# Reordering the first stage of a two-layer transformer kernel: scales, first keys, weight requests

### What is the reference?

```python
ln_out = _ln(hidden_states, ln_w, ln_b)      # hidden_states = _layernorm(x)
def _fp8_linear_pertensor(x, wq, w_scale, in_scale):
    xq = _div_clamp_fp8(x, in_scale)         # x / in_scale, clipped, rounded to fp8
    return einsum('bsi,oi->bso', xq * in_scale, wq) * w_scale
q  = _ln(_fp8_linear_pertensor(ln_out, wq, wq_scale, q_in_scale), qln_w, qln_b)     # per head
k  = _ln(_fp8_linear_pertensor(ln_out, wk, wk_scale, k_in_scale), kln_w, kln_b)
v  = _fp8_linear_pertensor(ln_out, wv, wv_scale, v_in_scale)
qx = _ln(_fp8_linear_pertensor(ln_out, wqx, wqx_scale, qx_in_scale), qxln_w, qxln_b)
kx, vx = split(einsum('bsi,oi->bso', cond, w_kv_x), 2)                              # the context
kx = _ln(kx, kxln_w, kxln_b)
out = concat(_gqa(q, k, v), _gqa(qx, kx, vx))    # 16 heads, 8 groups; then fp8 and wproj
```

### What does the change do?

The scales of the inputs get a function and a semaphore of their own (`input_scales`), and the other parameters are worked out later, behind the variances of the keys. The half of the first high part that VectorE makes gets a semaphore. The first half of the keys is summed in another order: for each row tile both high parts first, then both low parts, with a wait for the low parts between them. SyncE asks for the context's key weights only when the first keys' weights have landed.

```diff
@@ sync
         sp.dma_start(ctxT[:].rearrange("p t a s -> p (t a s)"), P["ctxT"]).then_inc(ctx_in, 16)
+
+        sp.wait_ge(w_k0_in, 16)
         context_in(0, w_kx_in)
@@ scalar
         def first_queries_out():
+            act.wait_ge(scales_ready, 1)
             act.wait_ge(qT_done, 1)
...
         input_scaled(1)
-        act.wait_ge(scales_ready, 1)
+        act.wait_ge(in_scales_ready, 1)
         input_high(0)
@@ vector
+        def input_scales():
+            for kind in range(4):
+                last = nc.vector.tensor_scalar(in_scale[:, kind, :], vin[:, :, 2 + kind], sca[:, kind:kind + 1],
+                                               FP8_SHIFT, ALU.mult, ALU.mult)
+            last.then_inc(in_scales_ready, 1)
+
         def parameters():
-            for kind in range(4):
-                tick(nc.vector.tensor_scalar(in_scale[:, kind, :], vin[:, :, 2 + kind], sca[:, kind:kind + 1], FP8_SHIFT,
-                                             ALU.mult, ALU.mult))
             tick(nc.vector.tensor_scalar(inv_smooth[:], smooth, FP8_SHIFT, None, ALU.mult))
             tick(nc.vector.tensor_scalar(out_scale[:], sca[:, 4:5], sca[:, 5:6], FP8_SHIFT, ALU.mult, ALU.mult))
             settle()
             tick(nc.vector.reciprocal(inv_smooth[:], inv_smooth[:]))
-            for kind in range(2):
-                tick(nc.vector.tensor_scalar(q_affine[:, kind, :], vec[:, 4 * kind:4 * kind + 2], HEAD_SCALE, None,
-                                             ALU.mult))
-            settle()
-            nc.vector.tensor_copy(in_scale[:, 0, 0:1], in_scale[:, 0, 0:1]).then_inc(scales_ready, 1)
+            tick(nc.vector.tensor_scalar(q_affine[:, 0, :], vec[:, 0:2], HEAD_SCALE, None, ALU.mult))
+            settle()
+            nc.vector.tensor_scalar(q_affine[:, 1, :], vec[:, 4:6], HEAD_SCALE, None, ALU.mult
+                                    ).then_inc(scales_ready, 1)
...
         def first_input_high():
             dve.wait_ge(xq_ready, 1)
+            dve.wait_ge(in_scales_ready, 1)
             kind, kt = KINDS[0], 1
-            tick(nc.vector.tensor_scalar(xs_hi[:, kind, kt, :], xq[:, 0, kt, :], in_scale[:, kind, kt:kt + 1], None,
-                                         ALU.mult))
+            nc.vector.tensor_scalar(xs_hi[:, kind, kt, :], xq[:, 0, kt, :], in_scale[:, kind, kt:kt + 1], None,
+                                    ALU.mult).then_inc(xs_half_ready, 1)
...
             if i == 0:
-                settle()
+                dve.wait_ge(xs_half_ready, 1)
...
         def first_queries_out():
+            dve.wait_ge(scales_ready, 1)
             dve.wait_ge(qT_done, 2)
...
         normalised()
-        parameters()
+        input_scales()
         first_input_scaled()
...
         key_variances(0)
+        parameters()
         first_query_statistics(0)
@@ tensor
+        def first_keys():
+            pe.wait_ge(w_k0_in, 16)
+            pe.wait_ge(xs_hi_ready, 1)
+            pe.wait_ge(xs_half_ready, 1)
+            for t in range(TT):
+                for n, part in enumerate((xs_hi, xs_lo)):
+                    if n:
+                        pe.wait_ge(xs_ready, 1)
+                    for kt in range(KT):
+                        last = nc.tensor.matmul(ps[:, K_BANKS[0][t]], part[:, K_IN, kt, t * 128:(t + 1) * 128],
+                                                w_kv[:, 0, 0, kt], start=kt + n == 0, stop=kt + n == KT)
+                last.then_inc(k_done, 1)
...
-        def keys(half):
-            pe.wait_ge((w_k0_in, w_k1_in)[half], 16)
-            pe.wait_ge(xs_ready, KINDS.index(K_IN) + 1)
-            for t in range(TT):
-                linear(ps[:, K_BANKS[half][t]], K_IN, t, w_kv[:, 0, half], k_done)
+        def second_keys():
+            pe.wait_ge(w_k1_in, 16)
+            for t in range(TT):
+                linear(ps[:, K_BANKS[1][t]], K_IN, t, w_kv[:, 0, 1], k_done)
...
-        keys(0)
+        first_keys()
         queries(0)
-        keys(1)
+        second_keys()
         context_keys()
```

More of the change, by code:

```diff
@@ L163, in attention_layer0 @@
     (params_in, ctx_in, w_kx_in, w_vx_in, w_k0_in, w_k1_in, w_v0_in, w_v1_in, w_out_in, x_in, consts_ready,
-     scales_ready, exp_warmed, blocks_zeroed) = semaphores(
+     scales_ready, in_scales_ready, xs_half_ready, exp_warmed, blocks_zeroed) = semaphores(
         "params_in ctx_in w_kx_in w_vx_in w_k0_in w_k1_in w_v0_in w_v1_in w_out_in x_in consts_ready scales_ready "
+        "in_scales_ready xs_half_ready "
         "exp_warmed blocks_zeroed")
```

### What did one profiled run look like?

One profiled execution on the slowest core, in us unless ns is written; L12 is line 12 of the kernel. 1 busy time (PEld: TensorE's weight loads), 2 busy tenths in 40 slices (PEclk: granted clock), 3 DMA queues, 4 the chain that ended last, 5 costly groups with the idle time before them and its releaser, 6 DMA issues.

```text
span 177.4 us, 3521 instructions; the slowest of 8 cores (176.4 to 177.4 us)
## 1 busy us (share of the span) xinstructions
PE 159.7 (90%) x1096; PEld 140.0 (79%) x1096; DVE 139.8 (79%) x526; ACT 109.8 (62%) x334; POOL 53.6 (30%) x87
## 2 busy tenths in 40 slices
PE   4987969999999999999999998989999999898770
PEld 4966548579999999989988886989899977597660
DVE  1997887966988879999999898577997769578461
ACT  3293494679898976788896978544555654531410
POOL 7903435273852450805335000020041102000500
PEclk9999999999999999999999999999999999999999
DMA  4989999999996999600000000000000000000001
GB/s 92 205 240 364 325 326 208 163 163 274 320 134 210 334 312 288 232 4 0 2 0 4 0 0 2 4 0 2 0 4 0 0 0 4 0 0 4 0 2 61
DMA packets 6343, 18.99 MB, mean 107 GB/s; under 512 B 1772, under 2 KB 3380, under 8 KB 5812
## 3 DMA queue, kind: packets, MB, share of 16 engines
q0 software_dynamic: 2016, 10.75, 24.0%
q1 hardware_dynamic: 4308, 8.01, 16.1%
HBM read 20.59 MB, written 0.26 MB: 118 GB/s over the span
## 4 chain that ended last, share of the span: by engine, by line
PE 51%; DVE 21%; ACT 13%; DMA 7%; issue 4%; POOL 1%; DVEq 0%; ACTq 0%; POOLq 0%
PE ps L1776 7%; PE ps L733 7%; DMA w_q<-in_w_q 7%; PE ps L1791 5%; ACT a_p L370 4%; PE ps L830 3%; PE ps L857 3%; ACT a_px L372 3%; DVE a_top L627 2%; DVE a_q_stats L523 2%; PE ps L816 2%; PE ps L1827 2%; PE ps L763 2%; DVE work L619 2%; PE ps L844 2%
## 5 line engine op out<-in xcount | busy, mean ns | idle before, releaser
L231 POOL TENSOR_TENSOR a_q_rstd<-a_q_var,minus_half 128x8 f32<-128x8 f32 x8 | 13.3, 1660 | 34.4 <-DVE a_q_var L527 34.4
L370 ACT ACTIVATE a_p<-ps,a_top 128x256 f32<-128x256 f32 x32 | 15.4, 482 | 12.2 <-DVE a_top L628 12.0
L830 PE MATMUL ps<-work 128*128 128x256 f32 x64 | 20.0, 395 | 1.1 <-DVE a_kxT L576 1.1
L1168 POOL TENSOR_TENSOR late_rstd<-late_mv,minus_half 128x1 f32<-128x1 f32 x6 | 3.5, 588 | 52.4 <-DVE late_mv L1429 52.4
L58 PE MATMUL ps<-ident 128*128 128x128 f32 x120 | 16.8, 296 | 2.6 <-POOL ident L256 2.6
L733 PE MATMUL ps<-w_q,xs_parts 128*128 128x256 f32 x128 | 17.5, 289 | 1.3 <-DMA w_q<-in_w_q 1.2
L58 PEld LDWEIGHTS ps<-ident 128*128 128x128 f32 x120 | 16.1, 212 | 3.1 <-POOL ident L256 2.6
L857 PE MATMUL ps<-a_pT,work 128*128 128x256 f32 x64 | 17.4, 394 | 1.1 <-ACT a_pxT L379 1.1
L733 PEld LDWEIGHTS ps<-w_q,xs_parts 128*128 128x128 f32 x128 | 15.9, 190 | 2.6 <-DMA w_q<-in_w_q 1.7
L1776 PE MATMUL ps<-w_q,xs_parts 128*128 128x256 f32 x100 | 17.0, 295 | 0.3 <-issue 0.3
L627 DVE TENSOR_REDUCE a_top<-ps 128x1 f32<-128x256 f32 x32 | 13.4, 419 | 3.9 <-PE ps L831 3.2
(11 more groups left out here) (240 smaller groups left out, 409.5 us busy)
## 6 DMA issues: line engine op xcount, KB each, us to landing
w_q<-in_w_q POOLq DMA_DIRECT2D x8, 512.0 KB, 14.9
late_up<-in_up SPq DMA_DIRECT2D x1, 2304.0 KB, 15.3
w_q<-in_up POOLq DMA_DIRECT2D x1, 2304.0 KB, 11.9
a_w_kv<-in_w_kv POOLq DMA_DIRECT2D x4, 512.0 KB, 13.0
a_w_kvx<-in_w_kvx SPq DMA_DIRECT2D x4, 512.0 KB, 9.6
a_w_out<-in_w_out POOLq DMA_DIRECT2D x1, 2048.0 KB, 19.6
late_down<-in_down SPq DMA_DIRECT2D x1, 1152.0 KB, 18.0
late_w_kv<-in_a_wkv SPq DMA_DIRECT2D x1, 512.0 KB, 8.9
```

The costliest lines, as they stand in the source:

```text
L231: nc.gpsimd.tensor_tensor(out, var, minus_half[0:rows, 0:columns], ALU.pow).then_inc(ready, 1)
L370: nc.scalar.activation(p[:, s, t], ps_s[:, t, 0:S], ACT.Exp, bias=top[:, s, t, 0:1], accum_out=total[:, s, t, 0:1])
L830: nc.tensor.matmul(ps_s[:, t, 0:S], qT[:, g % 2, 0, rows], kT[:, g, :], start=True, stop=True)
```

### What were the times without the change?

| what | value |
|---|---|
| time, median of 3 runs | 178.69 us (178.5 to 178.74) |
| the profiled execution's own time | 179.14 us |
| its span | 177.4 us, cores 176.4 to 177.4 |
| granted TensorE clock of the cores | 0.992 to 0.998 |
| TensorE matmul busy | 159.7 us (90%) |
| VectorE busy | 139.8 us (79%) |
| ScalarE busy | 109.8 us (62%) |
| GpSimd busy | 53.6 us (30%) |
| the chain that ended last, by engine | PE 51%, DVE 21%, ACT 13%, DMA 7%, issue 4% |

### What was predicted before the run?

The prediction took the stage as bound by different engines at different moments, the first queries' weights holding TensorE until 14.74 us. It summed 178.69 - 0.47 = 178.2 us, range 177.4 to 178.8.

### What happened to the run time?

The edit cost 3.2% of the run time.

The changed kernel took 184.51 us (median of 4 runs, 183.84 to 184.6) against 178.62 us of the kernel before (178.5 to 178.74): a ratio of 1.0321, 95% interval 1.0306 to 1.0337. It is 5.9 us slower; the forecast was 0.47 us faster.

What follows compares the result with a forecast made beforehand.

Steps and rivals of the forecast that it cites:

- The step that failed: Landing of the context's key weights on the DMA engines: requested later, at about 8 us, yet expected in time for TensorE.
- shares the engines about evenly: Ground for holding a late landing less likely: the queue requesting the context's key weights gets about an even DMA share.
- The stated way to a slower end: Context's key weights take 12.28 us, land at 20.3, 1.5 us behind their use at 18.75: 180.2 us; slower had chance 0.15.
- The first queries' weights stopped holding TensorE: These weights come three to four us earlier; VectorE's parts hold TensorE instead, and the first queries end about 1.5 us earlier.
- The parameter block: On VectorE, 0.87 us of work leaves the front and fills the 0.83 us wait ahead of the query statistics at 16.50.
- The high part of the first rounded input: ScalarE's part, started at 9.68 us, moves earlier by about its 0.15 us of idle time.
- the first keys, forecast at about 10.1 us: TensorE starts the first keys at about 10.1 us instead of 11.44 and ends them some 0.9 us earlier.
- the 0.47 us of the forecast: The context statistics' wait for TensorE until 20.74 us disappears, the whole forecast gain of 0.47 us.

### Why was the prediction wrong?

**The main cause.** The context's key weights came too late. The change put their request behind the landing of the first keys' weights, which moved it from 2.2 us to 9.9 on the slowest core, and they landed about 12 us later, at 21.9; TensorE, which ran out of other work at 17.35, stood 4.57 us. With that one wait taken out of the changed kernel it took 178.96 us, and that one wait put into the kernel before took it from 178.74 to 183.94. The rest of the change is worth nothing either way: 0.2 us slower without the late request. The two together are 5.4 of the 5.9 us; where the last 0.5 us come from was not looked for.

**The step that failed** was the landing. The forecast put TensorE's wait for the context's key weights at nothing, and held a late landing less likely because the queue that asks for them "shares the engines about evenly". The even share came, but not from the request on. From 9.9 to 13.7 us GpSimd's queue alone moved data, 1.25 MB, and SyncE's not one packet. Then, until 21.9 us, the two moved 1.34 and 1.31 MB, as even as forecast; 1.05 MB of the 1.31 are the context's key weights, the rest the context's values, which SyncE asked for at 14.5 us. An estimate from these rates: had SyncE's queue had half of the 325 GB/s from its request on, 1.05 MB would have taken 6.5 us and landed at about 16.4 us; with the 1.0 us before a first packet that was the least with GpSimd's requests held back it is 17.4, about when TensorE ran out of work.

The transfer was not slower than before the change. In the kernel before, the second of the two requests, at 2.65 us, took 13.4 us to land, at 16.1, and that did no harm with the use at 18.75. What the change took away is the head start: between the request at 9.9 and the use at 17.35 there were 7.5 us.

What went ahead were requests that GpSimd had made before: the second keys', the values' and three later query groups' weights, most of it needed after the context's keys. With the 1.5 MB of the later queries' weights asked for only behind GpSimd's first two powers of variances, SyncE's first packet still moved 3.1 to 4.4 us after the request, but from there on its queue had the larger share, and seven of eight cores started the context products at 18.1 to 18.7 us. With the values' requests held back too, the first packet moved after 1.0 to 1.7 us, and all eight cores started by 17.62, without waiting for these weights, though the request was as late as in the changed kernel. So it is the late request together with the requests ahead of it that makes the wait. By what mechanism SyncE's queue first stands behind GpSimd's requests and then shares evenly is not shown. The Trainium skill says in "DMA: Bandwidth & Descriptors", section "Issuing engines are not separate DMA queues", that DMAs of sync and gpsimd end up on the same 16 engines and interleave; the trace agrees from 13.7 us on, where the two queues' packets took 53% and 51% of the 16 engines' time, and in the 3.8 us before it shows no interleaving.

**The stated way to a slower end came true, and was too cheap.** It had the weights 1.5 us behind their old use, for 180.2 us, by the 12.28 us that the first queries' weights had taken. The 12 us came out, counted from 9.9 us and not from 8 as the forecast had it: the first keys' weights, whose landing releases the request, landed at 8.0 to 9.9 us on the eight cores, and the slowest core is the one at 9.9. That two different mixtures of transfers both took 12 us is not shown to be more than chance. And it left out the clock. After 4.57 us without work TensorE was granted 0.58 of its clock, and eight products took 3.33 us, not 1.89. With products of the identity, results not used, that kept it at work for 3.7 us of the wait, the kernel took 183.36 us, 1.15 us less than the change's 184.51, with 1.94 us for the products on six of eight cores. The Trainium skill names in "TensorE: Matmul & The Clock Gate", part 1, two states of the clock, 1.2 and 2.4 GHz; the trace agrees: the granted clock was 1.00 over these products before and 0.50 from 21.92 to 24.60 us after, and one such product took 592 ns before (median of the eight on a core) and 1,061 ns after on a core that waited 4.57 us.

**What it had right.** The first queries' weights stopped holding TensorE, which waited 0.17 us for VectorE's parts instead, and the first queries ended about 1.5 us earlier, as forecast. The parameter block did fill VectorE's gap ahead of the query statistics, which moved by 0.16 us only (16.50 to 16.34). One reading was too strong: the 12.28 us of the first queries' weights are the time from request to landing, and TensorE itself stood idle for them 1.24 us.

**A smaller miss.** The high part of the first rounded input (ScalarE's step ahead of the first keys) was forecast 0.15 us earlier and came 0.05 us earlier (9.68 to 9.63), and the first keys, forecast at about 10.1 us, began at 10.80. With the parameter block gone VectorE stood idle 0.69 us for the transposed rows: TensorE makes them behind 22 products of the identity that only keep it at work, which took 5.06 us on that core. Both halves of the high part were done by 10.14 us, but TensorE had 26 more such products ahead of the first keys, from 7.98 us on, and went from them to the keys without idle time, on all eight cores. The forecast left these products out. The keys therefore gained 0.6 us, not 0.9.

**The parts hang together.** Early first queries were bought by the late context. With the request early again TensorE waited 1.92 us on the slowest core for the first queries' weights and began the context products at 18.86 us, as before; so the 0.47 us of the forecast was not to be had by the rest alone.

### What carries over to other kernels?

A request that is put behind a landing has a deadline: price it as the time from its new issue to its first use, against a transfer of the same size that had as much in flight around it, and read who else is in flight from the other queue's requests, by bytes and stretch by stretch. Here 12 us in one sum read as two to one, and were 3.8 us of none and 8.2 us of an even share. Moving one queue's request back helps only if what then runs ahead of it is needed earlier; here 1.25 MB went ahead of its first packet and 1.34 MB beside it, most of which could have waited. The pause of TensorE was paid twice here, once as the wait and once as slow products behind it, and one late core of eight sets the time.

### What did the runs show of the hardware that was not expected?

- A request of SyncE's behind a row of GpSimd's requests moved no packet for 3.6 to 4.5 us on the eight cores, while GpSimd's queue moved 1.2 to 1.4 MB; from its first packet on the two queues shared evenly (350 packets against 352 from 14 to 21.9 us). With the values' and later requests of GpSimd held back, the first packet came after 1.0 to 1.7 us. The mechanism was not tried.
- SyncE's queue alone, with two requests of 512 KB, moved 0.80 MB in 2 us with the engines full, on core 7 with GpSimd's requests held back; from the request to GpSimd's going on behind its landing the 1 MB took 5.65 to 8.42 us on the eight cores.
- The same eight products took 1.94 us on every core that had paused for up to 1.74 us, 2.40 and 2.69 us on two cores that had paused for 1.97 and 2.58 us, and 2.54 to 3.68 us on the cores of the changed kernel, which had paused for 2.89 to 4.57 us.
- One product of the identity in the program is two in the trace: 34 of them were 68 products and took 7.75 us.
- The first 22 products of the identity on a core took 4.2 to 5.1 us, while the 26 behind them took 3.07 us on most cores; the profile's granted clock reads 1.00 in both stretches, so that column did not tell the difference there.
